# Heads normalised on ScalarE, context steps off GpSimd, cross and feed-forward in one block, a fourth Wo slot, low-rank products side by side

### What is the reference?

```python
x = layernorm(x + attention(x) @ Wo)          # 2 x 512 x 1024, 16 heads of 64, rotary, causal
q1 = (clip(round(x / s1 + z1), 0, 255) - z1) * s1
q2 = (clip(round(ctx / s2 + z2), 0, 255) - z2) * s2
x = layernorm(x + q1 @ q2)                    # ctx 1024 x 1024
Wg, Wu, Wd = (NF4[codes] * absmax for each)   # 2752 hidden, blocks of 64
h = relu(x @ Wg + x @ g_a @ g_b) * (x @ Wu + x @ u_a @ u_b)
x = layernorm(x + h @ Wd + h @ d_a @ d_b)
```

### Which lines change?

The row maximum is negated in its own reduction and the factor 1/8 is put into the rotary table of the queries. A head's division by its sum goes from VectorE to ScalarE. The centring of the context goes from GpSimd to VectorE, the row term of the cross product from GpSimd to ScalarE. Wo gets a fourth slot, in the tile of the queries. Three VectorE stages of the weight tiles come after the second layer norm. Attention, cross product and feed-forward share one block, so TensorE waits for the norm alone. The up half of a low-rank product comes right behind the gate half, as the first product of its sum. The places of ReLU and copies in the feed-forward's stages move.

```diff
-WO = 3
+WO = 4
@@ attention_phase, sync
+            load_wo(WO - 1)
+            for i in range(O_TILES):
+                load_wo(WO + i)
                 deq.feed(sp, p + i)
-                for i in range(WO + 2 * i, min(WO + 2 * i + 2, KT)):
-                    load_wo(i)
@@ gpsimd
-            def center_ctx(i):
-                pool.wait_ge(ctx_rounded, i + 1)
-                t = ctx_raw[:, i % 2]
-                nc.gpsimd.tensor_scalar(ctx_q[:, i], t, ROUND + 255.0, -(ROUND + QMID), ALU.min, ALU.add
-                                        ).then_inc(ctx_done, 1)
...
-                if i < KT:
-                    center_ctx(i)
...
-            pool.wait_ge(row_ready, 1)
-            pool.wait_ge(base_step, 1)
-            nc.gpsimd.tensor_scalar(base, base, row_term, 0.0, ALU.add, ALU.add).then_inc(base_step, 1)
@@ scalar
-                    nc.scalar.activation(prob(i), score[:, i % 2], ACT.Exp, bias=row_max[:, i:i + 1], scale=scale,
+                    nc.scalar.activation(prob(i), score[:, i % 2], ACT.Exp, bias=row_max[:, i:i + 1],
                                          accum_out=row_sum[:, i:i + 1]).then_inc(exp_done, 1)
+                h = i - 1
+                if 0 <= h < HEADS:
+                    act.wait_ge(inv_done, h + 1)
+                    nc.scalar.activation(prob(h), prob(h), ACT.Copy, scale=row_sum[:, h:h + 1]).then_inc(norm_done, 1)
...
+            deq.term(act, WO_END + 2)
+            act.wait_ge(row_ready, 1)
+            act.wait_ge(base_step, 1)
+            nc.scalar.activation(base, base, ACT.Identity, bias=row_term).then_inc(base_step, 1)
@@ vector
+                dve.wait_ge(ctx_rounded, i + 1)
+                nc.vector.tensor_scalar(ctx_q[:, i], t, ROUND + 255.0, -(ROUND + QMID), ALU.min, ALU.add
+                                        ).then_inc(ctx_done, 1)
...
-                    nc.vector.tensor_reduce(row_max[:, i:i + 1], score[:, i % 2], AX_X, ALU.max).then_inc(max_done, 1)
-                    dve.wait_ge(max_done, i + 1)
-                    nc.vector.tensor_scalar(row_max[:, i:i + 1], row_max[:, i:i + 1], -scale, None, ALU.mult
+                    nc.vector.tensor_reduce(row_max[:, i:i + 1], score[:, i % 2], AX_X, ALU.max, negate=True
                                             ).then_inc(neg_done, 1)
...
-                    dve.wait_ge(inv_done, h + 1)
-                    nc.vector.tensor_scalar(prob(h), prob(h), row_sum[:, h:h + 1], None, ALU.mult
-                                            ).then_inc(norm_done, 1)
...
-            for stage in range(WO_END + 1, EARLY * STAGES - 1):
-                deq.step(dve, stage)
+            deq.step(dve, WO_END + 1)
...
-            ln2.finish(dve, x1[:], x1[:], last)
-            deq.step(dve, EARLY * STAGES - 1)
+            ln2.finish(dve, x1[:], x1[:], last).then_inc(x2_ready, 1)
+            for stage in range(WO_END + 2, EARLY * STAGES):
+                deq.step(dve, stage)
@@ ffn_phase
-        block = ctx.enter_context(nc.Block())
...
-        gate_ready = [9, 13, 21, 29, 40, 51]
-        ready = [10, 17, 25, 34, 45, 52]
-        turned = [14, 22, 30, 39, 50, 52]
+        gate_ready = [12, 16, 23, 31, 39, 46]
+        ready = [13, 19, 27, 35, 43, 50]
+        turned = [17, 24, 32, 40, 47, 52]
...
+            sp.wait_ge(cross_added, 2)
...
+            pe.wait_ge(x2_ready, 1)
...
                 gate_up(c, 0)
+                bank_free(c, 1)
                 low_rank(c, 0)
+                low_rank(c, 1, first=True)
                 turn_h(c - 1)
...
-                gate_up(c, 1)
-                low_rank(c, 1)
+                gate_up(c, 1, begun=True)
@@ kernel
-            "in_rope_k": rotary_table(0, S), "in_rope_q": rotary_table(first, T),
+            "in_rope_k": rotary_table(0, S), "in_rope_q": rotary_table(first, T, HD ** -0.5),
```

More of the change, by code:

```diff
@@ L536, in root, with attention_phase @@
         self.nc.scalar.activation(self.rstd[:, 1:2], self.rstd[:, 0:1], ACT.Sqrt).then_inc(self.root_done, 1)
-def attention_phase(nc, deq, ident, ident_b, qT, kT, v, x1, mask, mask_landed, qc, scales_landed, x, w_o, ctx_dram):
+def attention_phase(nc, live, block, deq, ident, ident_b, qT, kT, v, x1, mask, mask_landed, qc, scales_landed, small, ln1, ln2,
+                    y_added, x2_ready, x, w_o, ctx_dram):
     with ExitStack() as ctx:
         sb = lambda n, s, d=F32: ctx.enter_context(nc.sbuf_tensor(n, s, d))
-        sem = lambda n: ctx.enter_context(nc.semaphore(n))
+        sem = lambda n: live.enter_context(nc.semaphore(n))
         ctx_q = sb("ctx_q", [P, KT, D], BF16)
@@ L553, in attention_phase @@
         oT = sb("oT", [P, PAIRS, T])
-        wo = sb("wo_slots", [P, WO, D])
+        wo_own = sb("wo_slots", [P, WO - 1, D])
+        wo = [wo_own[:, i] for i in range(WO - 1)] + [qT[:].rearrange("p c n -> p (c n)")]
         ctx_raw = sb("ctx_raw", [P, 2, D])
@@ L557, in attention_phase @@
         q1T = sb("q1T", [P, KT, T], BF16)
-        small = sb("small", [P, 8])
         unused, q_sum, mid_sum, row_term, q_scale, q_shift, shift_part = (small[:, i:i + 1] for i in range(7))
-        ln1, ln2 = Norm(ctx, nc, "ln1"), Norm(ctx, nc, "ln2")
         col_term, xq, base, sunk = ctx_raw[:, 0], v[:, 0], v[:, 1], v[:, 2]
@@ L580, in attention_phase @@
         score_done = sem("score_done")
-        max_done = sem("max_done")
         neg_done = sem("neg_done")
@@ L602, in attention_phase @@
         acc_done = sem("x_acc_done")
-        y_added = sem("cross_added")
-        block = ctx.enter_context(nc.Block())
-        scale = float(HD) ** -0.5
         TRANSPOSE, VALUES, COPY_OUT = 2, 3, 4
@@ L626, in load_wo @@
                     sp.wait_ge(o_done, i - WO + 1)
-                sp.dma_start(wo[:, i % WO], w_o[i]).then_inc(wo_landed[i % WO], 16)
+                sp.dma_start(wo[i % WO], w_o[i]).then_inc(wo_landed[i % WO], 16)
             def load_ctx(i):
@@ L642, in _ @@
                         load_ctx(p - A_TILES)
-                    if p - A_TILES < WO:
+                    if p - A_TILES < WO - 1:
                         load_wo(p - A_TILES)
@@ L647, in _ @@
             sp.dma_start(x1[:], x).then_inc(x_landed, 16)
-            for i in range(O_TILES + X_TILES):
+            load_wo(WO - 1)
+            for i in range(O_TILES):
+                load_wo(WO + i)
                 deq.feed(sp, p + i)
-                for i in range(WO + 2 * i, min(WO + 2 * i + 2, KT)):
-                    load_wo(i)
+            for i in range(O_TILES, O_TILES + X_TILES):
+                deq.feed(sp, p + i)
         @block.gpsimd
@@ L718, in project @@
                 for n in range(2):
-                    last = nc.tensor.matmul(acc[:, n], oT[:, p], wo[:, p % WO, n * BANK:(n + 1) * BANK],
+                    last = nc.tensor.matmul(acc[:, n], oT[:, p], wo[p % WO][:, n * BANK:(n + 1) * BANK],
                                             start=p == 0, stop=p == PAIRS - 1)
@@ L791, in _ @@
             nc.scalar.activation(sunk, q1[:], ACT.Copy, accum_out=q_sum).then_inc(q_summed, 1)
-            for stage in range(WO_END + 2, EARLY * STAGES):
+            deq.term(act, WO_END + 2)
+            act.wait_ge(row_ready, 1)
+            act.wait_ge(base_step, 1)
+            nc.scalar.activation(base, base, ACT.Identity, bias=row_term).then_inc(base_step, 1)
+            for stage in range(WO_END + 3, EARLY * STAGES):
                 deq.term(act, stage)
@@ L886, in _, with ffn_phase @@
                 last = ln2.half(x1, n)
-            ln2.finish(dve, x1[:], x1[:], last)
-            deq.step(dve, EARLY * STAGES - 1)
-def ffn_phase(nc, deq, x1, ident, gu_lora_a, gu_lora_b, d_lora_a, d_lora_b, out):
+            ln2.finish(dve, x1[:], x1[:], last).then_inc(x2_ready, 1)
+            for stage in range(WO_END + 2, EARLY * STAGES):
+                deq.step(dve, stage)
+def ffn_phase(nc, live, block, norm, cross_added, x2_ready, deq, x1, ident, gu_lora_a, gu_lora_b, d_lora_a, d_lora_b, out):
     NC = len(CHUNKS)
@@ L914, in ffn_phase @@
         y_first = ps("y_first", [P, BANK])
-        norm = Norm(ctx, nc, "ln3")
         la_landed = sem("la_landed")
@@ L992, in weights, with bank_free, gate_up @@
                 return late[:, i % LATE]
-            def gate_up(c, m):
+            def bank_free(c, m):
+                wait(pe, *((h_done, c) if m and c < NC - 1 else (relu_done, c + m)))
+            def gate_up(c, m, begun=False):
                 wide = CHUNKS[c]
@@ L997, in gate_up @@
                 to = gu_bank(c, m)
-                wait(pe, *((h_done, c) if m and c < NC - 1 else (relu_done, c + m)))
+                if not begun:
+                    bank_free(c, m)
                 for kt in range(KT):
@@ L1004, in gate_up, with low_rank @@
                         tile = weights(n)
-                    last = nc.tensor.matmul(to, x2T[:, kt], tile[:, k * wide:(k + 1) * wide], start=kt == 0, stop=False)
+                    last = nc.tensor.matmul(to, x2T[:, kt], tile[:, k * wide:(k + 1) * wide],
```

(38 more changed lines are left out.)

### Where does the old version spend its time?

How to read it: one execution, slowest core, us unless ns; L and a number is a source line. 1 busy time by engine, 2 the same in 40 slices (tenths; PEclk the granted TensorE clock), 3 DMA queues, 4 the chain that set the end, 5 groups by cost and what they waited for, 6 DMA issues and landing times. The chain is left out here.

```text
span 466.3 us, 4344 instructions; the slowest of 8 cores (456.4 to 466.3 us)
## 1 busy us (share of the span) xinstructions
PE 372.9 (80%) x1222; PEld 206.9 (44%) x1222; DVE 317.4 (68%) x374; ACT 313.4 (67%) x343; POOL 291.7 (63%) x161
## 2 busy tenths in 40 slices
PE   2999799699998987586757633498999998759993
PEld 1447345588786244253432211253444442434641
DVE  0276999994565689999979576387587877850003
ACT  0559777865898776566688642599899999850000
POOL 1256666866487398888786727378788798870000
PEclk9999899799999557978879866598999999779997
DMA  8999876899984698445244900475666342336601
GB/s 206 334 334 313 270 224 225 211 327 337 330 272 170 179 303 299 153 147 163 71 151 127 330 17 0 90 253 190 222 229 207 109 146 74 118 136 206 244 1 45
DMA packets 28600, 90.51 MB, mean 194 GB/s; under 512 B 4160, under 2 KB 5568, under 8 KB 28512
## 3 DMA queue, kind: packets, MB, share of 16 engines
q1 hardware_dynamic: 28576, 90.23, 61.0%
HBM read 76.58 MB, written 11.01 MB: 188 GB/s over the span
## 5 line engine op out<-in xcount | busy, mean ns | idle before, releaser
L270 POOL TENSOR_TENSOR ring<-ring,scale_rows 128x1024 f32<-128x1024 f32 x66 | 170.0, 2576 | 85.6 <-DVE ring L250 84.4
L250 DVE TENSOR_TENSOR ring<-term_b,sum 128x1024 f32<-128x1024 f32 x66 | 80.7, 1222 | 37.6 <-ACT term_b L191 33.3
L1005 PE MATMUL gu<-ring,x2T 128*128 128x512 f32 (+1 forms) x192 | 86.6, 608 | 13.4 <-ACT h L1084 7.1
L191 ACT ACTIVATE bent<-code,slope_bias 128x1024 f32<-128x1024 int32 x66 | 75.4, 1142 | 32.1 <-DMA code<-in_codes 26.3
L241 DVE SCALAR_TENSOR_TENSOR sum<-term_a,sum 128x1024 f32<-128x1024 f32 x66 | 80.4, 1218 | 23.9 <-ACT term_a L191 20.3
L258 POOL TENSOR_SCALAR sum<-code 128x1024 f32<-128x1024 int32 x66 | 75.3, 1141 | 21.4 <-DMA code<-in_codes 15.9
L227 DVE TENSOR_SCALAR clamp_a<-code 128x1024 f32<-128x1024 int32 x66 | 66.6, 1009 | 25.3 <-DMA code<-in_codes 22.5
L191 ACT ACTIVATE term_a<-bent,slope_bias 128x1024 f32<-128x1024 f32 x66 | 73.0, 1106 | 12.4 <-DVE sum L241 12.4
L191 ACT ACTIVATE bent<-bent,slope_bias 128x1024 f32<-128x1024 f32 x66 | 75.2, 1140 | 0.0
L191 ACT ACTIVATE term_b<-clamp_a,slope_bias 128x1024 f32<-128x1024 f32 x66 | 72.9, 1105 | 0.0
L429 PE MATMUL qkv_acc<-x_all,w_qkv_slots 128*128 128x512 f32 x128 | 59.2, 625 | 12.6 <-DMA x_all<-in_xT 9.1
(11 more groups left out here) (112 smaller groups left out, 354.4 us busy)
## 6 DMA issues: line engine op xcount, KB each, us to landing
code<-in_codes SPq DMA_DIRECT2D x66, 512.0 KB, 7.2
w_qkv_slots<-in_w_qkv SPq DMA_DIRECT2D x24, 512.0 KB, 11.6
spill<-ring SPq DMA_DIRECT2D x20, 512.0 KB, 11.1
late<-spill SPq DMA_DIRECT2D x20, 512.0 KB, 5.0
ctx_raw<-in_ctx SPq DMA_DIRECT2D x8, 512.0 KB, 4.6
wo_slots<-in_w_o SPq DMA_DIRECT2D x8, 512.0 KB, 8.5
scale_rows<-in_scales SPq DMA_DIRECT2D x10, 256.0 KB, 4.2
x_all<-in_xT SPq DMA_DIRECT2D x4, 512.0 KB, 10.7
```

The source lines that it names most:

```text
L191: self.nc.scalar.activation(out, src, ACT.Prelu, bias=self.bias[:, j:j + 1], scale=scale, alpha=alpha).then_inc(done, 1)
L250: self.nc.vector.tensor_tensor(self.ring[:, slot_of(p)], self.term_b[:], total, ALU.add).then_inc(self.b_added, 1)
L270: self.nc.gpsimd.tensor_tensor(slot, slot, rows, ALU.mult).then_inc(self.weight_ready, 1)
L1005: last = nc.tensor.matmul(to, x2T[:, kt], tile[:, k * wide:(k + 1) * wide], start=kt == 0, stop=False)
```

### How long did it take before?

| | before |
|---|---|
| median of three runs (lowest to highest) | 469.04 us (468.14 to 469.41) |
| profiled execution, its time | 468.2 us |
| its span (slowest core) | 466.3 us |
| PE busy | 372.9 us, 80% |
| DVE busy | 317.4 us, 68% |
| ACT busy | 313.4 us, 67% |
| POOL busy | 291.7 us, 63% |

### What did the forecast say?

The prediction took the start of TensorE's feed-forward as the bound, after heads, Wo and cross product in series. Gains of 12, 3, 3, 4 and about 1 us sum to 23: 469 to 446 us, range 438 to 457.

### Faster or slower?

The edit saved 4.4% of the run time.

The changed kernel takes 448.0 us (median of 4 runs, 445.94 to 450.14), the kernel before in the same comparison 468.59 us: a ratio of 0.9564, 95% interval 0.9507 to 0.9622. The forecast was 446 us with a range of 438 to 457. Some executions of one and the same kernel are slower throughout, at a lower granted clock of TensorE on half of the chip; the ratios and intervals here leave them out, the medians do not.

The account below looks back on a forecast made before the run.

Parts of the forecast that it names:

- the head stage: Heads: VectorE's 10.23 us period loses 3.1 us and gains a centring step of 0.7 to 1.4; eight periods give 12 us.
- GpSimd's relief: Heads: GpSimd loses 3.7 us of centring per tile, and VectorE's 1.52 us clamps, which run beside it, may shorten.
- its lower bound of 7.1: Heads: low end of the 7.1 to 8.5 us that VectorE would need per period of two heads and one tile.
- 1.2 us for the negation: Heads: the two negations taken from VectorE, 0.15 us of the 3.1 us removed per period, over eight periods.
- ScalarE was forecast to stay below VectorE: Heads: ScalarE gets two operations of about 0.55 us on roughly 6.5 us, staying below VectorE's 7.1 to 8.5 us.
- a floor at 8.7 us per period: Heads: TensorE, whose groups there sum to about 70 us, may set the period at 8.7 us.
- Wo, forecast -3 us: Wo: a fourth slot removes most of TensorE's 5.7 us wait, but VectorE's own four tiles limit the gain to 3 us.
- Cross product, forecast -3 us: Cross product: the row term's addition, 3.7 us on GpSimd, holds VectorE for 3.21 us; on ScalarE it is short: 3 us.
- The end of the block, forecast -4 us: Block boundary: the feed-forward's transposes start at the second normalisation, not after all engines meet: 4 us.
- the moved steps would only fill waits for ring slots: Behind the second norm: the three moved VectorE steps fill time in which it now waits for ring slots.
- The feed-forward, forecast -1 us: Feed-forward: ten low-rank products shrink and the ReLUs move: about 1 us.
- The forecast's way to a slower kernel: Heads stay at 10.2 us through ScalarE's hop, weight tiles come 8 us later, against 7 gained: 471 us; slower given 0.02.

### Why was the prediction right, and where it missed?

The main cause of the gain of 20.6 us is the head stage: 82.0 us before and 67.5 us after, 14.5 us less. It was forecast at 12 us, on the reading that VectorE had no idle time in its 10.23 us per two heads and one weight tile and would be relieved of two normalisations. That reading was right, but it was only part of the cause. A second limit lay just under the first: with VectorE free of the normalisation but the centring step left on GpSimd, the period stays at 9.51 us, set by a loop in which GpSimd multiplies a weight tile, centres and scales the context (3.68 us for the centring in the kernel before), and VectorE rounds it and makes the next tile. GpSimd is busy for 9.03 of these 9.51 us. With the centring moved alone, the shortest period is 8.30 us; with both moved, 7.58 us. In the whole kernel, the normalisation put back cost 452.8 - 448.0 = 4.8 us, the centring put back 7.3 us, and both 9.1 us: they are not independent, as the normalisation mostly fills the idle time of the loop.

The forecast named GpSimd's relief only as a possible shortening of VectorE's clamps. In the shortest periods the clamp became longer: it took 1.52 us before, beside the centring, and takes 2.40 us after, beside the multiplication. What became shorter is the rounding step, from 1.52 to 0.81 us. The forecast's own terms (10.23 less 3.1, plus 0.7 to 1.4) give VectorE 7.8 to 8.5 us; its lower bound of 7.1 rests on the shorter clamps that did not come.

With both put back the heads take 78.1 us, 3.9 us less than before. In the heads the negation (0.15 us per period by its starts) and the factor 1/8 are then still changed, and the forecast had 1.2 us for the negation. In the trace of that kernel the rounding step takes 0.69 us where it took 1.52 us, and one normalisation 0.49 us where it took 1.29 us, so that most periods are 9.5 us and no longer 10.23: a small shift let both miss GpSimd's instructions. That reading is argued from the traces; no run took the negation back, and the cause of these 3.9 us is not shown.

ScalarE was forecast to stay below VectorE, with two operations of 0.55 us on top of 6.5 us, about 7.6. The normalisation takes it 0.72 us each time, and from 208.19 to 215.86 us it goes through two heads in 7.67 us without a gap; in a period of 7.58 us it is busy for all of it, on five of the eight cores. So in the shortest periods two engines are full at once. That relieving VectorE alone would now give little is an estimate from these figures; no run tried it.

TensorE was forecast as a floor at 8.7 us per period. That missed for the single period and came out on average. The estimate summed TensorE's lengths over the whole stage, where the granted clock was 0.75 on the slowest core. At a granted clock of 1.00 TensorE needs 5.97 us, and the period is 7.58 us. In an earlier period, at 0.74, TensorE is busy for all of 9.80 us. Over the stage VectorE waits 3.6 to 8.4 us for TensorE's scores, on the eight cores, and the mean period is 67.5 / 8 = 8.4 us.

Wo, forecast -3 us: nothing on average over the cores (23.2 to 23.4 us). The fourth slot did take TensorE's wait for Wo slots on the slowest core from 5.7 to 3.0 us (1.8 and, for the new slot, 1.2), and VectorE's wait for TensorE's last product from 2.7 to 0.5 us, mean over the cores. But VectorE's own four weight tiles now end the stage, or nearly so, and they take longer, as VectorE waits for ScalarE's terms: 4.1 us in this stage, where it waited 0.8 us before. Where ScalarE comes out of the heads with idle time these waits are shorter, 2.5 us with the normalisation back on VectorE and 1.9 us with the centring back on GpSimd, and the stage takes 22.7 and 22.4 us. So the forecast took the length of the tiles as given while the change loaded the engine that feeds them. This is read from the waits of these kernels; none of them was made to test it.

Cross product, forecast -3 us: -4.0 us. The row term took GpSimd 3.7 us and takes ScalarE 1.13 us. The 3.21 us wait of VectorE behind it is gone; in its place VectorE begins its last addition after an idle time of 1.05 us, so this gave 2.2 us. The other 1.8 us are the clamp and the sum that VectorE now makes behind the second norm. This is read from the traces; no run put the row term back.

The end of the block, forecast -4 us: +1.0 us. This is the step that failed. The forecast followed TensorE to the turned activations, which do come right behind the norm, but not on to their copy. The change moved that copy on ScalarE from behind one stage of weight tiles to behind three. TensorE waits 6.1 us for it, and VectorE 7.24 us for a ring slot. With the copy behind one stage again, the stage took 4.0 instead of 8.2 us and the kernel 442.0 us. So the forecast sentence that the moved steps would only fill waits for ring slots left out ScalarE, where the stages of the weight tiles put ahead of the copy delay it.

The feed-forward, forecast -1 us: -4.3 us. The size was wrong because the last ReLU, behind which TensorE waited 5.4 us before, was not priced. With the old places of the ReLUs, products and copies the stretch took 121.6 us instead of 117.9, the wait for the last ReLU being 5.68 us again, and the kernel 451.6 us. The low-rank products side by side, in the forecast's single microsecond too, gave nothing: with the halves apart the kernel took 447.8 us.

The start of the kernel, which the change does not touch, was 1.9 us longer in this execution; in the six experiments it was 151.1 to 152.6 us, so this is spread between executions. The total came out near the forecast partly by luck: the heads and the feed-forward gave 6 us more than forecast and the cross product and column sums 2 us more, while Wo, the block's end and the start gave back 10 us.

The forecast's way to a slower kernel did not come about. It had the heads staying at 10.2 us per period through the added step on ScalarE, and the shortest period is 7.58 us. Its sum is off by one: 469 + 8 - 7 is 470 us, not 471.

### What carries over to other kernels?

When an engine without idle time is relieved, look for the next loop before counting the gain: follow one instruction of each other engine around its period (who releases it, how long until it comes again), since the busy times of the trace before do not show it: GpSimd was busy for 8.31 of 10.24 us, and one relieved engine was enough to leave it the limit at 9.51. Add up the engine that takes over the work as well: here ScalarE came out full, and the next stage paid for it. When a phase is let start sooner, follow the data through every engine up to the first real product; one copy, put behind two more stages of background work, took back the whole 4 us here. In a stage that ends with background tiles, place the short steps that free a bank (here the last ReLU) ahead of the last tiles.

### What did the hardware show that was not expected?

VectorE's clamp of 128 x 1024 takes 0.68 us alone, 1.52 us beside GpSimd's centring and 2.40 us beside GpSimd's multiplication. In the kernel before:

```profile
174.50 3.68 POOL L665 TENSOR_SCALAR ctx_q<-ctx_raw 128x1024 bf16<-128x1024 f32 x1
```

```profile
174.62 1.52 DVE L227 TENSOR_SCALAR clamp_a<-code 128x1024 f32<-128x1024 int32 x1
176.06 1.21 DVE L241 SCALAR_TENSOR_TENSOR sum<-term_a,sum 128x1024 f32<-128x1024 f32 x1
```

The centring lasts until 178.18 us, but the clamp beside it is done at 176.14. In the changed kernel the other case:

```profile
210.37 2.35 POOL L270 TENSOR_TENSOR ring<-ring,scale_rows 128x1024 f32<-128x1024 f32 x1 [2.49 <-DVE ring L250]
```

There the clamp starts at 210.87 and ends at 213.27 us, 0.55 us behind the end of the multiplication at 212.72. The Trainium skill, "SBUF — State Buffer", section "Who interferes with whom", says that VectorE and GpSimd share a pair of ports as an exclusive lock, and that an instruction of VectorE in a two-port mode that issues second is fully blocked while GpSimd's lasts. If the clamp runs in such a mode, it waits for the end of GpSimd's instruction; the second case agrees with that, the first does not, as the clamp ended 2.04 us ahead of the centring. The measurement decides; in which mode the clamp runs is not shown.

GpSimd's one-input steps on 128 x 1024 differ by their operations: minimum and addition 3.68 us (f32 to bf16), addition and addition 3.71 us (f32 to f32), but multiplication and addition 1.19 us (f32 in place) and minimum and maximum 1.04 us (int32 to f32), the last two at their shortest.

Two low-rank products over 32 rows each, one over rows 0 to 31 and one over rows 32 to 63, one right behind the other, last 1.13 us together, as long as one of them alone (1.12 us). The Trainium skill, "TensorE: Matmul & The Clock Gate", section "Part 3: Packing small matmuls — row/col tiling", says that products in different row groups run at once; the trace agrees.
